# A decoder layer with experts on one core: norm weights on TensorE, two payload buffers and a new order of the group loop

**Profile.** How to read it: one execution, slowest core, us unless ns; L and a number is a source line. 1 busy time by engine, 2 the same in 40 slices (tenths; PEclk the granted TensorE clock), 3 DMA queues, 4 the chain that set the end, 5 groups by cost and what they waited for, 6 DMA issues and landing times.

```text
span 564.4 us, 9682 instructions
## 1 busy us (share of the span) xinstructions
PE 400.2 (71%) x2195; PEld 348.8 (62%) x2196; DVE 411.4 (73%) x1044; ACT 262.8 (47%) x558; POOL 294.3 (52%) x351
## 2 busy tenths in 40 slices
PE   2678968689488684995857403099999999999500
PEld 1567857678387674874746302078888888888300
DVE  0595999999999999999998663135555555565388
ACT  2557656585575685765644422043434434333100
POOL 1361624537748748567583735526565655665500
PEclk9898979889698798897876555589999999999855
DMA  8868300000200101102001462565544444550098
GB/s 308 293 192 318 164 19 2 19 1 1 92 7 30 69 0 58 39 1 98 1 35 45 175 277 79 186 176 171 150 141 147 147 141 144 148 157 16 16 409 320
DMA packets 36031, 67.62 MB, mean 120 GB/s; under 512 B 6547, under 2 KB 27168, under 8 KB 35360
## 3 DMA queue, kind: packets, MB, share of 16 engines
q1 hardware_dynamic: 28320, 49.93, 26.6%
q0 software_dynamic: 7680, 17.33, 8.6%
HBM read 43.37 MB, written 28.05 MB: 127 GB/s over the span
## 4 chain that ended last, share of the span: by engine, by line
DVE 44%; PE 28%; issue 12%; POOL 6%; DMA 6%; SPq 2%; ACT 1%; DVEq 1%; POOLq 0%; ACTq 0%
PE pB L716 12%; PE pC L729 6%; DVE prod L976 5%; DVE WGU L1103 5%; POOL xs_scratch L481 4%; DVE prod L965 4%; DVE prod L968 3%; DVE WGU L1268 3%; PE pA L708 3%; DMA xs_scratch<-PAY,place 2%; DVE st L953 2%; POOL z_scratch L510 2%; DMA X<-in_x 2%; PE pY L724 2%; PE pY L555 2%
## 5 line engine op out<-in xcount | busy, mean ns | idle before, releaser
L510 POOL DMA_INDIRECT z_scratch<-YB,scol x96 | 94.5, 985 | 76.0 <-issue 52.2
L716 PE MATMUL pB<-WGU,YB 128*128 x384 | 99.9, 383 | 0.0
L481 POOL DMA_INDIRECT xs_scratch<-PAY,place x64 | 74.0, 1156 | 26.9 <-issue 19.3
L716 PEld LDWEIGHTS pB<-WGU,YB 128*128 128x128 f32 x384 | 73.5, 192 | 10.3 <-issue 0.4
L555 PE MATMUL pY<-YB,TOEP 128*128 128x144 f32 x256 | 64.1, 336 | 13.2 <-ACT YB L790 9.4
L1243 DVE COPY YB<-pY 128x128 f32<-128x128 f32 x96 | 28.0, 292 | 59.6 <-PE pY L724 59.4
L917 ACT ACTIVATE YB<-pB 128x128 f32<-128x128 f32 x96 | 26.7, 278 | 90.6 <-PE pB L716 90.5
L539 PE MATMUL pA<-WGU,WG 128*128 128x256 f32 x64 | 28.7, 626 | 44.2 <-DVE WGU L1150 44.2
L729 PE MATMUL pC<-WDN,YB 128*128 x192 | 57.9, 384 | 0.0
L555 PEld LDWEIGHTS pY<-YB,TOEP 128*128 128x128 f32 x256 | 46.0, 216 | 16.4 <-ACT YB L790 10.7
L470 POOL TENSOR_TENSOR YB<-ctx_f 128x512 f32<-128x512 f32 (+3 forms) x64 | 52.8, 858 | 5.3 <-PE pY L556 5.3
(11 more groups left out here) (162 smaller groups left out, 968.9 us busy)
## 6 DMA issues: line engine op xcount, KB each, us to landing
WGU<-z_scratch SPq DMA_DIRECT2D x16, 512.0 KB, 9.6
YB<-xs_scratch SPq DMA_DIRECT2D x48, 136.0 KB, 2.1
prod<-xs_scratch SPq DMA_DIRECT2D x48, 136.0 KB, 2.2
WGU<-in_w_gu SPq DMA_DIRECT2D x1, 5126.0 KB, 16.0
xs_scratch<-zeros SPq DMA_DIRECT2D x1, 4352.0 KB, 15.4
WDN<-in_w_dn SPq DMA_DIRECT2D x1, 4096.0 KB, 18.5
X<-in_x SPq DMA_DIRECT2D x8, 256.0 KB, 2.9
ctx_f<-in_ctx_t SPq DMA_DIRECT2D x8, 256.0 KB, 2.6
```

The lines of the kernel that those rows point to most:

```text
L481: pool.indirect_dma_start(out=xs_dram, out_offset=bass.IndirectOffsetOnAxis(place[:, q:q + 1], 0), in_=PAY[:, q, :], in_offset=None).then_ ...
L510: pool.indirect_dma_start(out=z_dram, out_offset=bass.IndirectOffsetOnAxis(scol[:, u:u + 1], 0), in_=res[u % NR], in_offset=None, bounds_c ...
L716: last = nc.tensor.matmul(pB[:, (u % 2) * 512:(u % 2) * 512 + 2 * INNER], xgT[u % 2][:, k * P:(k + 1) * P], WGU_E[:, bass.ds(e * NC + k, 1 ...
```

**Starting point.**

| | before |
|---|---|
| median of 3 runs | 562.38 us (562.24 to 564.26) |
| the profiled execution | 566.37 us, span 564.4 us |
| VectorE busy | 411.4 us (73%) |
| TensorE matmul busy | 400.2 us (71%) |
| GpSimd busy | 294.3 us (52%) |
| ScalarE busy | 262.8 us (47%) |
| last scatter of the payload landed | 363.9 us |
| pieces of weights in `WGU`, KB: with experts 0 to 6, then two more | 1792, 5126 and 1274 |

**Computes.**

```python
# 1: gated recurrence (16 heads of 16), on xn = layernorm(x)
x_conv = silu(causal_depthwise_conv(xn, conv_w, conv_b))          # 4 taps
q, k = l2norm(heads(xn @ Wq.T)), l2norm(heads(xn @ Wk.T)); v = heads(xn @ Wv.T)
input_gate = sigmoid(x_conv @ Wig.T + b_ig)
gamma      = sigmoid(x_conv @ Wg.T + b_g)                        # one per head
mem[t]     = gamma[t] * mem[t-1] + (input_gate * k * v)[t]
out = group_norm((group_norm(mem) * mn_w + mn_b) * q) * gn_w + gn_b   # norms over the 16 of a head
x   = x + (out * sigmoid(x_conv @ Wog.T + b_og)) @ Wo.T
# 2: long convolution of ctx's products, 16 heads of 8
kv = einsum('bhil,bhjl->bijhl', ctx, ctx)
y  = causal_convolution(kv, ssm_kernel) + kv * D
x  = x + einsum('bijhl,bhil->bjhl', y, layernorm(x))
# 3: 32 experts, 4 for each token
h = layernorm(x); top 4 of softmax(h @ router_w.T), their weights normalized to sum 1
x = x + sum over the 4 of weight * (silu(h @ wg.T) * (h @ wu.T)) @ wd.T
```

**Modification.** The memory's norm weight goes into a copy of the centring matrix (`CW`), and TensorE multiplies the memory by it in a second product after the one whose squares give the variance; VectorE then does o = (o + bias row) * qn. `qw` and `qb` are gone. There are two payload buffers with a semaphore each (`PAY0` in the room of expert weights, `PAY1`). Weights of experts 5 and 6 move from the early load to the late ones, which become three. Group 1's input is loaded before the third set of constants. The group loop is written out on all engines, and each engine's order of pieces within an iteration is new: TensorE and ScalarE number several pieces by another iteration, and VectorE does a group's elementwise products 5 to 7 (by shift) at the end of one iteration and 0 to 4 in the next. The diff, cut:

```diff
-ELOW = 7
+ELOW = 5
...
         def payload_free(engine, g):
-            if not (isinstance(g, int) and g == 0):
-                engine.wait_ge(scattered, landed(g - 1))
+            if g >= 2:
+                engine.wait_ge(scattered[g % 2], landed(g // 2 - 1))
+        def payload(g):
+            return (PAY0, PAY1)[g % 2]
...
+        CW = sb("CW", [P, NC, P])
...
-        bt, gam, og, qw, qb = (high(G * C) for _ in range(5))
+        bt, gam, og = (high(G * C) for _ in range(3))
...
+        PART4 = taken[0]
+        PAY0 = high(G * TOPK * ROW).rearrange("p (q r) -> p q r", r=ROW)
...
                 if n == 2:
                     sp.dma_start(ctx_f[:], ctx_t[0]).then_inc(ctx_in.sem, 16)
+                    x_in.done(sp, 0)
+                    sp.dma_start(X2[:, G:2 * G, :], x[G:2 * G].rearrange("b t c -> t b c")).then_inc(x_in.sem, 16)
...
-            sp.dma_start(WGU[:, PART3:], w_gu[:, PART3:]).then_inc(high_in, 16)
+            sp.dma_start(WGU[:, PART3:PART4], w_gu[:, PART3:PART4]).then_inc(high_in, 16)
+            sp.wait_ge(scattered[0], landed(NG // 2 - 1))
+            sp.dma_start(WGU[:, PART4:], w_gu[:, PART4:]).then_inc(high_in, 16)
...
# GpSimd
                 if active(i, 5):
                     pay_ready.done(pool, i - 5)
-                    weight_step.done(pool, i - 5, 3)
+                    place_step.done(pool, i - 5, 4)
                     pool.nop(nofuse=True)
                     for q in range(G * TOPK):
-                        pool.indirect_dma_start(out=xs_dram, out_offset=bass.IndirectOffsetOnAxis(place[:, q:q + 1], 0),
-                                                in_=PAY[:, q, :], in_offset=None).then_inc(scattered, 16)
+                        pool.indirect_dma_start(out=xs_dram, out_offset=bass.IndirectOffsetOnAxis(place[:, (i - 5) % 2, q:q + 1], 0),
+                                                in_=payload(i - 5)[:, q, :], in_offset=None).then_inc(scattered[(i - 5) % 2], 16)
                 if active(i, 1):
-                    nc.gpsimd.tensor_tensor(as_tok(qw), as_tok(qn), ROWS[:, 0:1, :].to_broadcast([P, G, C]),
-                                            ALU.mult).then_inc(qw_ready.sem, 1)
-                    nc.gpsimd.tensor_tensor(as_tok(qb), as_tok(qn), ROWS[:, 1:2, :].to_broadcast([P, G, C]),
-                                            ALU.mult).then_inc(qb_ready.sem, 1)
...
# TensorE, after the product with center
+                if active(i, 1):
+                    memsq.done(pe, i - 1)
+                    if first(i - 1):
+                        pe.wait_ge(cw_ready, 1)
+                    for b in range(G):
+                        for c in range(NC):
+                            last = nc.tensor.matmul(as_tok(pM)[:, b, c * P:(c + 1) * P], as_chan(mem)[:, c, b * T:(b + 1) * T],
+                                                    CW[:, c, :], start=True, stop=True)
+                    last.then_inc(mw_mm.sem, 1)
...
# VectorE
+            def weigh_center():
+                nc.vector.tensor_tensor(CW[:, :, :], CST[:, 1:2, :].to_broadcast([P, NC, P]),
+                                        ROWS[:, 0, :].rearrange("p (c k) -> p c k", c=NC), ALU.mult).then_inc(cw_ready, 1)
...
-                    nc.vector.tensor_tensor(o, o, qw, ALU.mult).then_inc(o_step.sem, 1)
+                    nc.vector.tensor_tensor(as_tok(o), as_tok(o), ROWS[:, 1:2, :].to_broadcast([P, G, C]), ALU.add).then_inc(o_step.sem, 1)
                     o_step.done(dve, i - 2, 2)
-                    nc.vector.tensor_tensor(o, o, qb, ALU.add).then_inc(o_step.sem, 1)
+                    nc.vector.tensor_tensor(o, o, qn, ALU.mult).then_inc(o_step.sem, 1)
...
# VectorE, order of the products: before all in the iteration of stage 3
                 if active(i, 3):
                     q2T_ready.done(dve, i - 3)
                     products(5, 8, prods_of5)
-                if active(i, 3):
-                    products(3, 5, prods_of3)
-                if active(i, 3):
-                    products(2, 3, prods_of2)
-                if active(i, 3):
-                    products(0, 2, prods_of0)
# and after, in the first part of the next iteration
+                if active(i, 4):
+                    products(0, 2, prods_of0)
+                if active(i, 4):
+                    products(3, 5, prods_of3)
+                if active(i, 4):
+                    products(2, 3, prods_of2)
+                if active(i, 4):
+                    prods_of2.done(dve, i - 4)
+                    sum_products(i - 4, 0)
+                    sum_products(i - 4, 1)
...
-            for i in range(5):
-                body(i)
-            with dve.Fori(5, NG) as i:
-                body(i)
-            for i in range(NG, NG + 5):
+            for i in range(NG + 5):
                 body(i)
```

More of the change, by code:

```diff
@@ L330, in program @@
         normed = (xn_ready, q2_ready, h_ready)
-        scattered = sem("scattered")
+        scattered = [sem(f"scattered{i}") for i in range(2)]
+        cw_ready = sem("cw_ready")
         gu_in = sem("gu_in")
@@ L379, in load_ctx @@
                 pairs.done(sp, g - 1)
[L380 to L385, removed]
+                sp.dma_start(ctx_f[:], ctx_t[g]).then_inc(ctx_in.sem, 16)
+            load_x(2)
             sp.wait_ge(zeros_set, 1)
             sp.dma_start(xs_dram.rearrange("(e r) c -> r e c", r=SPAN)[0:MARGIN],
-                         zeros[:, :].rearrange("p (o c) -> p o c", o=1).to_broadcast([MARGIN, E, ROW]))\
-                .then_inc(zeroed, 16)
-            for g in range(3, NG):
+                         zeros[:, :].rearrange("p (o c) -> p o c", o=1).to_broadcast([MARGIN, E, ROW]))                .then_inc(zeroed, 16)
+            load_x(3)
+            load_ctx(1)
+            for g in range(4, NG):
                 load_x(g)
-            load_ctx(1)
             sp.dma_start(WGU[:, 0:ELOW * GUW], w_gu[:, 0:ELOW * GUW]).then_inc(gu_in, 16)
             sp.dma_start(WDN[:, :], w_dn).then_inc(gu_in, 16)
-            with sp.Fori(2, NG) as g:
+            for g in range(2, NG):
                 load_ctx(g)
@@ L416, in _ @@
             sp.wait_ge(zeroed, 16)
-            sp.wait_ge(scattered, landed(NG - 1))
+            sp.wait_ge(scattered[0], landed(NG // 2 - 1))
+            sp.wait_ge(scattered[1], landed(NG // 2 - 1))
             for u in range(NB):
@@ L436, in _ @@
         def _(pool):
-            for s in (*factor, qw_ready, qb_ready, gam_ready, pairs):
+            for s in (*factor, gam_ready, pairs):
                 pool.sem_inc(s.sem, s.per)
@@ L440, in _ @@
             pool.memset(xnT[:, :, :, 0:KC - 1], 0.0).then_inc(half_set, 1)
-            pool.memset(PAY[:, :, WEIGHT + 1:], 0.0).then_inc(half_set, 1)
-            pool.wait_ge(half_set, 3)
+            for rows_ in (PAY0, PAY1):
+                pool.memset(rows_[:, :, WEIGHT + 1:], 0.0).then_inc(half_set, 1)
+            pool.wait_ge(half_set, 4)
             def norm_factors(g, i):
@@ L562, in body @@
             def body(i):
[L563 to L595, removed]
+                if active(i, 0):
+                    xn_ready.done(pe, i)
+                    if first(i):
+                        pe.wait_ge(const_in[0], 16 * 2)
+                    transposed(xn, pV, xn_tr)
                 if active(i, 2):
@@ L622, in body @@
                 if active(i, 2):
+                    y_out.done(pe, i - 2, 5)
+                    if first(i - 2):
+                        pe.wait_ge(toep_ready, 2)
+                    toeplitz(6)
                     gated.done(pe, i - 2)
@@ L653, in body @@
                     toeplitz(7)
+                if active(i, 1):
+                    mem_ready.done(pe, i - 1)
+                    x1_ready.done(pe, i - 2)
+                    for b in range(G):
+                        for c in range(NC):
+                            last = nc.tensor.matmul(as_tok(pM)[:, b, c * P:(c + 1) * P], as_chan(mem)[:, c, b * T:(b + 1) * T],
+                                                    center, start=True, stop=True)
+                    last.then_inc(mem_tr.sem, 1)
+                if active(i, 3):
+                    h_ready.done(pe, i - 3)
+                    transposed(hn, pT, h_tr)
+                if active(i, 0):
+                    if first(i):
+                        pe.wait_ge(half_set, 4)
+                    if first(i):
+                        pe.wait_ge(const_in[1], 16 * 2)
+                    by_token(pV, feature, WV[:, :, :], v_mm)
+                if active(i, 1):
+                    memsq.done(pe, i - 1)
+                    if first(i - 1):
+                        pe.wait_ge(cw_ready, 1)
+                    for b in range(G):
+                        for c in range(NC):
+                            last = nc.tensor.matmul(as_tok(pM)[:, b, c * P:(c + 1) * P], as_chan(mem)[:, c, b * T:(b + 1) * T],
+                                                    CW[:, c, :], start=True, stop=True)
+                    last.then_inc(mw_mm.sem, 1)
```

(130 more changed lines are left out.)

314 lines of the change are left out of this document (102 added, 212 removed).

**After the run.** Faster: a run takes 5.0% less time than it did.

The kernel with the change takes 534.73 us (median of 4 runs, 532.95 to 536.82) against 562.31 us beside it: a ratio of 0.950, 95% interval 0.946 to 0.954, 27.6 us less. The profiled executions are 566.37 us before, which is 4.0 us above its own median, and 534.98 us after; spans in the traces are 564.4 and 533.1 us. In the rows DVE is VectorE, PE is TensorE, ACT is ScalarE, POOL is GpSimd, and SPq is the queue that issues plain DMAs.

A forecast was written before the change was run, and what follows sets the result against it. The prediction took VectorE to set the pace in the group loop, busy 29.17 us of 30. From 562.4 us it took 12 (drain), 2 (steady part) and 1 (start), giving 547 us, range 537 to 557.

The forecast's parts named there:

- the drain: Scatters of the last groups: two payload buffers remove 15.5 us of landings and copies, less 3.5 us for lateness: -12 us.
- the term for the steady part: Group loop: VectorE's operation count stays, idle time is 0.8 us in 30; less slowing beside GpSimd gives back 2 us.
- The start: Between 30 and 60 us, with 7.5 us of idle VectorE: early input and new orders may return 1 us.
- The forecast's rival: Group loop: longer chain between groups makes VectorE wait 2 us in each of eight, giving 566 us; chance of slower 0.06.
- the expert stage: The stage after the group loop and its scatters: claimed to stay as it is, with no term in the sum.

**Why the prediction was wrong.**

It had the direction right (0.89 for faster), but gave 547 us with 537 to 557 as its range; the kernel takes 534.7 us. Of 27.6 us it foresaw 15, 12 of them in the drain behind the last groups, where about 5 were found.

**The main cause of the gain is VectorE's busy time in the group loop, 24.6 us less for nearly the same operations, because GpSimd's elementwise products no longer run beside VectorE's long operations with two operands in SBUF (query products gone, pair products of the context beside other operations).** In the traces the convolution taps fell from 804 to 475 ns (15.8 us in 48), the second step of the product sums from 1940 to 1225 ns and the last sum from 1835 to 1107 ns (11.5 us in 16). The seven steps from group to group, taken between the additions that end the second sublayer of the first and of the last group, fell from 242.2 to 217.0 us. Putting either half back into the new kernel shows the price: with GpSimd's two products with the query done again, read by nobody, it took 544.1 us; with the pair products held 5 us so that they ran beside two-operand operations it took 546.2 us; VectorE's busy time rose by 10.3 and 10.0 us, the seven steps by 7.8 and 11.9, the time by 9.4 and 11.5.

**The rule behind it.** The Trainium skill, page "SBUF — State Buffer", section "Who interferes with whom", says that a VectorE instruction with two SBUF inputs contends with a GpSimd instruction that reads SBUF, and one with at most one SBUF input (outside certain fast modes) does not; the section "SBUF: two separate sides" calls the shared pair "an exclusive lock, not a bandwidth split", held by whoever starts first. The traces agree: beside GpSimd's pair products a subtraction of two SBUF tiles took 1.37 us instead of 0.69, a 192-wide product 0.98 instead of 0.35, while a reduction over one operand stayed at 0.69 and, in the kernel with the change, a product with one operand in PSUM at 0.67. Who starts first shows too: in the kernel before, the 2048-wide first step of the product sums began ahead of GpSimd's product with the query and kept its 2.28 us, and GpSimd's product took 2.67 us instead of 1.27. Two small casts of one operand were stretched as well in the kernel with the change (0.17 us to between 0.4 and 0.6 in some groups); whether they ran in one of those fast modes is not shown.

**The step that failed is the term for the steady part: 2 us for "what VectorE loses beside GpSimd".** It measured 24.6 us of VectorE's busy time and 25.2 us in the seven steps. The mechanism was named, and its size was thrown away. The prediction bounded the taps by 19 us (0.39 us in the first group, 0.80 on average, 48 of them) and counted 2, with the reason that GpSimd's pair products, which slow the taps, stay. The bound was near what the taps gave, 15.8 us; it was too high because 0.39 us is a sixth of six overlapping taps, and one of them by itself took 0.45 to 0.48 us. The pair products stay on GpSimd, but not beside the taps: the new order of VectorE puts the taps ahead of the statistics that GpSimd's queue waits for before its pairs, and what stands beside the pairs then are reductions of one operand, products with an operand in PSUM and small operations. The prediction also never asked what the query products, 34.7 us of GpSimd's time, were running beside; that was the product sums, whose stretching gave the other 11.5 us.

**The order is as much of the change as the removal.** With the norm weight moved to TensorE alone, in the old order, VectorE's busy time fell by 10.9 us and the kernel still took 561.7 us against 563.1: the addition of the second sublayer now waited 8.4 us in 8 groups (3.2 before) for TensorE, which has a burst of work behind VectorE's product k * v. With the pair products alone held behind the taps, the old kernel took 565.3 us, 2.2 more: the taps fell to 477 ns and other two-operand operations took up 14 of the 16 us. In the new kernel TensorE's gate products wait 9.6 us for their input instead of 44.2, which is the order's doing, as with the norm weight moved in the old order it was still 44.3. Neither the new order alone nor both halves in the old order were tried, nor was any single piece of the order, so the 25 us are not divided between removal and order.

**The drain was the right mechanism, mis-sized.** The term "12 us from two payload buffers" measured 4.8 us: with one buffer in the new kernel it took 539.5 us. The two landings and copies that the chain before showed (11.1 and 4.4 us) were taken off whole but for 3.5 us. But the last groups' own chains stand right behind them: in the new kernel the seventh group could not scatter before 309.7 us, nor could the eighth start before the 8 issues of the seventh ended at 320. Besides, the long landing of 9.20 us fell beside a weight load; with one buffer in the new kernel it was 5.1 us.

**The start: the term of 1 us came out at 0.8 in the two traces, near the forecast by luck.** It is a difference of two larger parts that the prediction didn't tell apart. The early input gives 5.7 us (without it the new kernel took 540.5 us), and the rest of the start must be some 5 us longer in the new order: without the early input the first group ended its second sublayer at 94.0 us, before the change at 89.1. The 0.8 itself is not settled, as the profiled execution before was 4.0 us above its median and, in the trace of the old kernel with the pair products held back, the same addition began at 85.9 us. If most of that excess lay in the start, the new start is no shorter; that would bring the parts, 31.3 us in the traces, near the 27.6 of the medians.

**The forecast's rival did not come true**: VectorE does not wait 2 us in each group for a longer chain. TensorE's second product fits in, and the expert stage stayed (200.2 us after its first gather, 199.7 before), as predicted. The writing out of the loop was not tried alone; in the kernel before, the taps were stretched in the written-out iteration ahead of the hardware loop (0.89 us on average) as in those of the loop (0.78 to 0.88).

**What to carry to other kernels.**

Where one engine is busy throughout, don't stop at its idle time: compare the duration of each group of its operations with its shortest one, and look at what GpSimd did at that moment; a two-operand operation in SBUF beside GpSimd's elementwise work cost here about twice its time, and small ones more (0.35 us became 0.98). Moving GpSimd's work pays only if it lands beside reductions, operands in PSUM or DMA issues, and only if no other engine's order stands right behind: in the old order one half alone gave 1.4 us less and the other 2.2 us more, while both together with the new order gave 25. A buffer that removes a wait is worth the time until the next thing that would have been waited for, not the length of the wait.

**What the runs showed that was not expected.**

- Stretching that was only moved hardly shrank: with the pair products held behind the taps of the old kernel, 15.9 us left the taps and VectorE's total fell by 1.8 us.
- GpSimd's issues of indirect DMAs did not stretch VectorE: products of 0.35 us kept that duration beside them. Its elementwise products stretched in their turn: the product with the bias row took 1.27 us at the shortest and 2.01 us on average.
- TensorE's granted clock between 150 and 240 us was 0.85 of the full 2.4 GHz before, where it stood still for the product k * v in each group, and 0.98 after, where the longest of those waits are gone. Since VectorE sets the pace there, no part of the gain was shown to come from it.
